# Prefill of the expert slots issued behind the weights and the first two images

**Profiler page.** The page is one execution under the profiler, slowest core; times in us unless marked ns, Lnnn a source line. Parts: engine busy times, 40 slices in busy tenths (PEclk is TensorE's granted clock), DMA queues, the critical chain, the costliest instruction groups (busy, mean ns, idle before and its releaser), DMA issues. The chain is left out here.

```text
span 1748.5 us, 29875 instructions
## 1 busy us (share of the span) xinstructions
PE 1273.1 (73%) x9604; PEld 1093.5 (63%) x9605; DVE 874.2 (50%) x2544; ACT 676.1 (39%) x1619; POOL 662.0 (38%) x655
## 2 busy tenths in 40 slices
PE   4004996996996987988979969910788777787772
PEld 3003975975966866867858758810577767676762
DVE  4004178377377376485484683541344544445443
ACT  0004515525434434444354255200355544444541
POOL 4000010720711611612513413524277666656662
PEclk9556996996996996996997988955899999999997
DMA  9993001301310310311311202113767998879887
GB/s 322 339 336 99 29 1 57 126 30 46 132 55 21 121 55 18 123 55 39 102 55 63 78 1 82 59 37 105 173 200 216 320 325 281 291 275 328 310 290 296
DMA packets 136788, 257.38 MB, mean 147 GB/s; under 512 B 15440, under 2 KB 101808, under 8 KB 133552
## 3 DMA queue, kind: packets, MB, share of 16 engines
q1 hardware_dynamic: 59184, 114.04, 21.1%
q0 software_dynamic: 29184, 80.32, 12.3%
q10 hardware_dynamic: 48304, 61.48, 10.7%
HBM read 113.51 MB, written 142.12 MB: 146 GB/s over the span
## 5 line engine op out<-in xcount | busy, mean ns | idle before, releaser
L339 POOL DMA_INDIRECT slots_dram<-x2t,slot x288 | 285.6, 992 | 484.1 <-DVE slot L832 391.4
L1081 POOL DMA_INDIRECT y_dram<-ybuf,y_to x320 | 308.9, 965 | 208.6 <-DVE ybuf L1210 144.4
L1210 DVE SCALAR_TENSOR_TENSOR ybuf<-bank,weight,pages_in 128x256 f32<-128x256 f32 x320 | 154.2, 483 | 240.6 <-PE bank L1120 240.6
L1120 PE MATMUL bank<-vals_sb,hT 128*128 x640 | 202.3, 398 | 91.1 <-issue 68.5
L487 PE MATMUL bank<-QK 98*96 98x96 f32 x384 | 67.6, 332 | 193.0 <-DVE QK L896 176.3
L1111 PEld LDWEIGHTS bank<-xT,key 128*128 128x128 f32 x1280 | 194.2, 193 | 19.9 <-ACT xT L1147 2.9
L1111 PE MATMUL bank<-xT,key 128*128 128x128 f32 x1280 | 196.8, 277 | 0.7 <-ACT xT L1147 0.6
L487 PEld LDWEIGHTS bank<-QK 98*96 98x96 f32 x384 | 57.3, 237 | 219.6 <-issue 138.7
L561 PE MATMUL bank<-PT,XT 96*128 96x96 f32 x1536 | 182.5, 273 | 0.0
L561 PEld LDWEIGHTS bank<-PT,XT 96*128 96x128 f32 x1536 | 177.8, 192 | 0.0
L1120 PEld LDWEIGHTS bank<-vals_sb,hT 128*128 128x128 f32 x640 | 97.6, 193 | 111.3 <-issue 111.3
(11 more groups left out here) (165 smaller groups left out, 2167.0 us busy)
## 6 DMA issues: line engine op xcount, KB each, us to landing
pages_in<-slots_dram SPq DMA_DIRECT2D x80, 520.0 KB
slots_dram<-x2t ACTq DMA_DIRECT2D x26, 1560.0 KB, 15.9
y_in<-y_dram SPq DMA_DIRECT2D x48, 768.0 KB, 5.5
XB<-in_x SPq DMA_DIRECT2D x8, 2304.0 KB, 8.6
out_dram<-o_out ACTq DMA_DIRECT2D x48, 384.0 KB, 4.7
R<-rsum_row SPq DMA_DIRECT2D x8, 1152.0 KB
y_dram<-ybuf,y_to POOLq DMA_INDIRECT x320, 3.5
slots_dram<-x2t,slot POOLq DMA_INDIRECT x288
```

The costliest lines, as they stand in the source:

```text
L339: nc.gpsimd.indirect_dma_start(out=slots_d, out_offset=bass.IndirectOffsetOnAxis(ap=slot[:, t, k:k + 1], axis=0), in_=x2t[:, t, :], in_off ...
L1081: nc.gpsimd.indirect_dma_start(out=y_d, out_offset=bass.IndirectOffsetOnAxis(ap=y_to[:, u % UN:u % UN + 1], axis=0), in_=ybuf[:, u % UN, : ...
L1120: nc.tensor.matmul(bank[6 + u % 2][:, 0:C], hT[:, u % XR, :], vals_sb[:, bass.ds(e, 1), :], start=True, stop=True).then_inc(y_ready, 1)
L1210: stt(ybuf[:, u % UN, :], bank[6 + u % 2][:, 0:C], weight[:, r, u % PG:u % PG + 1], pages_in[:, r, u % PG, 0:C], ALU.mult, ALU.add).then_i ...
```

**Starting point.**

| what | value |
|---|---|
| median of 3 runs | 1758.98 us (1753.63 to 1772.3) |
| the profiled execution: time / span | 1750.03 us / 1748.5 us |
| busy share PE / DVE / ACT / POOL | 73% / 50% / 39% / 38% |
| granted TensorE clock, mean | 0.863 |
| mean DMA rate over the span | 147 GB/s |

**Task.**

```python
x = x + conv_attention(_ln_c(x))          # q, k: 32 channels; softmax over 48 + 48 scores
t = _to_tokens(x)                          # 8 * 2304 tokens of 256
sel = jax.nn.sigmoid(_ln_t(t) @ expert_sel.T)
sel_val, sel_idx = jax.lax.top_k(sel, 2)
h = jax.nn.relu(jnp.einsum('td,edh->teh', _ln_t(t), keys))   # 32 experts, 256 -> 64
t = t + jnp.einsum('teh,te,ehv->tv', h, w, values)           # w: zero but for the top 2
```

**Patch.** Before the prefill, ScalarE now waits until the weights (10 small transfers, `w_loaded`) and images 0 and 1 (`x_loaded[0]`, `x_loaded[1]`) have landed. The wait for the weights stood behind the prefill before.

```diff
             act.wait_ge(const_ready, NCONST)
             act.wait_ge(tails_set, 2)
+            act.wait_ge(w_loaded, NW)
+            for p in range(2):
+                act.wait_ge(x_loaded[p], 16)
             for g in range(0, NPAGE, UN):
                 n = min(UN, NPAGE - g)
                 act.dma_start(slots_d[g * PAGE:(g + n) * PAGE, :].rearrange("(g p) n -> p g n", p=P),
                               x2t[:, 0:n, :]).then_inc(prefilled, 16)
-            act.wait_ge(w_loaded, NW)
```

**Outcome.** The edit cost 1.0% of the run time.

The changed kernel takes 1776.45 us (median of 18 runs, 1769.58 to 1788.2) against 1757.85 us for the kernel before in its own 18 runs beside it: ratio 1.0104, 95% interval 1.0081 to 1.0127, slower by 14 to 22 us. The predicted time was 1774 us, 0.9% slower, in a range of 1764 to 1785 us. The measured 1.04% lies just beyond the 1% at which the chances were split (0.55 for within, 0.42 for slower), and its interval spans that border.

The account below looks back on a forecast made before the run. The prediction took ScalarE's instruction queue, held by issuing the prefill, as the bound: prefill 23 us later, less 7.5 us given back, makes 15.5 us later. It forecast 1774 us, 0.9% slower, range 1764 to 1785 us.

Parts of the forecast that it names:

- ScalarE's queue bounds the start: Start of the kernel: issuing 27 prefill transfers holds ScalarE 130.71 us, until 137.79 us, and everything waits for it.
- The start of the prefill moves by 23 us: Ahead of image 0: second image issued near 22 us, landing some 8 us later, so the prefill starts near 30 us.
- a round of small constant copies in quiet queues: Ahead of the second image's load: such a round takes some 2 to 3 us without the prefill beside it.
- Its landing some 8 us later: Second image's load: issued near 22 us, it lands some 8 us later, as the first image does.
- Given back 7.5 us by what no longer shares the transfer engines: During the prefill: second image about 5.5 us, first image's tail and weights some 2 us, subtracted from the 23 us.
- the first image and the weights, put at 2 us: Prefill's beginning: the first image's tail and the weights no longer share the transfer engines, giving back some 2 us.
- The second image, put at 5.5 us: During the prefill: its 2.36 MB at the first image's 430 GB/s no longer share the engines, about 5.5 us given back.
- 15.5 us were forecast: Whole kernel: 23 us later start of the prefill less 7.5 us given back makes it 15.5 us later.
- Nothing is given back later: From image 0 to the end: the shift of ScalarE's start arrives in full; earlier constants and normalisation gain nothing.
- The prefill keeps its rate: Prefill stretch: 42.6 MB at 341 GB/s stay at about 125 us after the change.
- The rival: Prefill alone in the queues runs at 430 GB/s, takes 99 us, kernel ends at about 1748 us; no separate chance given.
- The 341 GB/s that the forecast took: Rate from 40 to 137.7 us, where the prefill is nearly alone; used to size it at about 125 us.

**Why the prediction was right, and where two of its terms missed.**

**The main cause.** The change makes the kernel slower because the transfer engines stand nearly empty before the second image is loaded, while the prefill of the slot table waits: 27 transfers, 42.6 MB, whose issuing keeps ScalarE from starting image 0. SyncE issues the second image's load only after two rounds of small constant copies, so from 7.0 to 34.3 us the engines moved 126 GB/s, where it was 331. ScalarE starts image 0 at 153.64 us in place of 137.79, 15.85 us later. The measured loss is 18.6 us between medians of 18 runs each, ratio 1.0104 with an interval of 14 to 22 us, so the shift lies within it; the 2.7 us between them can't be told from chance. With the second image loaded ahead of the small copies, and the waits all kept, ScalarE started at 139.32 us and the kernel took 1.0021 of the time before (0.9995 to 1.0048).

**ScalarE's queue bounds the start: right.** It was said that everything waits for ScalarE, which is held while it issues 27 transfers. With the issues spread over its work on image 0, it began at 39.84 us and the kernel took 1706.48 us in its one run, 53 us less than before. The transfers went on meanwhile at 323 GB/s from 39.8 to 164.8 us. The Trainium skill, page "DMA: Bandwidth & Descriptors", section "Issuing engines are not separate DMA queues", says that the time that a sequencer takes to initiate a transfer is usually small relative to the transfer itself. This trace is an exception to the usual case: 27 issues of up to 1560 KB held ScalarE for 130.71 us in the kernel before, with a median of 4.67 us each, against a median of 15.9 us from issue to landing.

**The start of the prefill moves by 23 us: too small, it moved by 27.32.** The term that was wrong is that for a round of small constant copies in quiet queues, sized at 2 to 3 us from another pair of copies that took 1.9 us. GpSimd waited 4.64 us for the first round (8.17 before), and the second round took another 4.5 us: the second image went out at 25.75, not near 22 us. Its landing some 8 us later was right (at most 8.57 us, since the prefill began at 34.32 us).

**Given back 7.5 us by what no longer shares the transfer engines: too small, it was 11.42.** Of its two terms, the first image and the weights, put at 2 us, gave nothing: a prefill that waited for those alone took 131.39 us to issue, not less than 130.71. The second image, put at 5.5 us by the rate at which an image loads alone, gave about 10: with its load also out of the way the issuing took 121.13 us. While it loaded beside the prefill, between 33 and 48 us of the kernel before, the queues moved this (columns: packets, MB, share of 16 engines):

```profile
q10 hardware_dynamic: 2786, 2.87, 64.9%
q1 hardware_dynamic: 272, 2.36, 41.0%
```

The prefill (q10) moved 2.87 MB in those 15 us, where its 336 GB/s alone would have given 5.04 MB. The 2.17 MB that it missed are 6.5 us of its rate, more than 5.5. Another 2.4 us lie at the end of the prefill: when the last issue was done, 1.49 MB of it were still to move where the second image had loaded beside it, and 2.31 MB where that image had landed before, so ScalarE was let go 0.82 MB sooner. The last microsecond or so of the 10 stays open. The kernels before and after the change show the same. Their transfer rates at the end of the prefill, from 100 to 150 us in the kernel before (slices of 1.25 us) and from 100 to 170 us in the changed one (1.75 us), are:

```profile
GB/s 335 339 335 335 336 339 334 337 339 335 335 338 338 334 337 339 334 335 339 338 334 334 339 337 335 336 339 334 336 338 337 335 337 334 198 98 26 3 0 7
```

```profile
GB/s 335 338 335 337 338 336 337 336 337 338 336 337 335 338 336 335 339 335 338 337 335 338 335 337 338 335 339 335 336 338 335 338 335 336 338 106 0 5 0 0
```

Before, the rate fades over some 4 us; in the changed kernel it stops within one slice, and 2.00 and 2.74 MB were left when the last issue was done (137.71 and 153.61 us). The rate fades in every profile in which something else moved beside the prefill, and stops sharply in the two in which nothing did (the changed kernel, and the one with the wait for the second image alone); why was not tested. The last step, from 121.13 to 119.29 us, goes with the second round of small copies, which in the changed kernel is over before the prefill starts; this was only argued. The two misses of about 4 us cancelled, which was luck: 15.5 us were forecast and 15.85 came.

**Nothing is given back later: right.** It was said that the shift of ScalarE's start reaches the end in full. The copies of image 0's maxima were 15.75 us late, and the least loss that the interval allows is 14 us. Behind those copies the changed kernel took 1594.86 us; in two profiles the kernel before took 1581.31 and 1595.96 us, so the difference between one pair of profiles shows nothing here. The edits agree: with the wait for the second image alone ScalarE started 16.22 us later than before and the median rose by 15.8 us; with that wait left out the figures were 5.55 and 4.4 us, and with the second image loaded first 1.53 and 0.7 us.

**The prefill keeps its rate: right.** The rival was that alone in the queues it might run at the 430 GB/s of an image load. Alone, from 34.30 to 154.00 us, it ran at 334 and 336 GB/s, and in the kernel before, from 50 to 60 us, when it was alone too, at 336. The 341 GB/s that the forecast took from the stretch from 40 to 137.7 us hold the end of the second image's load, issued at 33.55 us and landed 12.6 us later; at 336 GB/s the 42.6 MB take 127, not 125 us, in either kernel.

**What to carry to other kernels.**

The engine that issued these 27 large transfers was held until all but the last 2.0 MB of 42.6 MB had drained (before the change). Look for "idle, released by issue" ahead of an engine's first instruction, and add up the bytes ahead of it. When the transfers are a stage of their own like that, holding them back costs about the time in which the transfer engines stand empty (here 5.6 MB not moved, 16.7 us at the prefill's rate, against 15.85 us measured). Putting the awaited load at the head of its queue took that loss away, and spreading the issues over work that the engine has to do anyway gained 53 us on the kernel before. A wait is priced by what comes ahead of the awaited load in its own queue, not by the load alone, and a difference behind the changed place is checked against a second profile of the unchanged kernel before it is explained.

**What had not been expected of the hardware.**

Two constant copies of 36 KB, each from 4 rows to 4 rows, kept GpSimd waiting for 4.64 us in otherwise empty queues and 8.17 us beside the prefill, while two copies of 18 KB from 24 rows to HBM took 1.9 us in empty queues and 7.22 us beside the prefill.

One VectorE operation took seven times as long in the changed kernel, since the earlier copies brought GpSimd's select beside it. The timeline of the changed kernel:

```profile
18.73 2.50 POOL L327 TENSOR_SCALAR_AFFINE_SELECT Z<-Z 4x2304 f32<-4x2304 f32 x1
...
18.80 2.61 DVE L728 TENSOR_SCALAR owner<-pagei,pidx 32x320 f32<-32x320 f32 x1
```

And that of the kernel before:

```profile
18.97 0.37 DVE L726 TENSOR_SCALAR owner<-pagei,pidx 32x320 f32<-32x320 f32 x1
...
20.18 2.01 POOL L325 MEMSET Z<- 4x2304 f32 x1 [8.17 <-DMA QK<-Z]
```

It took 0.37 us before, when GpSimd was idle, and here it ends 0.18 us behind the select that began 0.07 us ahead of it. The Trainium skill, page "SBUF — State Buffer", section "Who interferes with whom", says that a tensor_scalar of VectorE in a two-port mode contends with GpSimd, and that the one that comes second is fully blocked until the first is done. The trace agrees with the blocking; it does not show in which mode the operation ran. It delayed the normalisation of image 0 by 2 us, which ScalarE, 112 us behind, hid.
